# VectorE's loop of two tiles written out in both steps of a graph kernel

## The edit

VectorE's loop over the pairs of frames becomes ten copies in a row, in both steps; the semaphore values and the addresses in them are constants. The instructions that compute, and their order, stay as they are. TensorE, ScalarE, GpSimd and SyncE keep their loops.

```diff
                 for f in range(4):
                     frame(f, f % 2, taken=f)
-                with loop(v, 2, HALF - 1) as j:
+                for j in range(2, HALF - 1):
                     frame(2 * j, 0, taken=3)
                     frame(2 * j + 1, 1, taken=3)
                 frame(T - 2, 0, taken=3)
```

## The program it belongs to

```python
for s in range(STEPS):                       # 2 steps
    Q, K = Xa @ W1, Xa @ W3
    logits = Q @ W2 @ K.T                    # 3327 x 3327
    # per row: keep the largest softmax weights until their sum reaches 0.9 (top-p), renormalise
    A = softmax(where(keep, logits, -inf), axis=1)
    Xf = Rf @ Xf                             # adjacency, rows normalised
    Xb = Rb @ Xb                             # adjacency, normalised by column sums
    Xa = A @ Xa
    Z = Z + (Xf @ U1[s] + Xb @ U2[s] + Xa @ U3[s])
Y = X + Z                                    # then layernorm with gamma, beta
```

## The kernel as it stood

| | |
|---|---|
| median of 3 runs | 3252.26 us (3248.95 to 3257.82) |
| profiled execution | 3258.55 us, span 3255.7 us |
| busy share | TensorE 82%, VectorE 75%, ScalarE 57%, GpSimd 17% |
| step 0, a looped frame (913.19 to 946.35) | 33.16 us; VectorE busy 28.44, TensorE 26.27, ScalarE 25.70 |
| step 1, 1600 to 1643 | VectorE busy 35.23 of 43 us, TensorE 37.85, ScalarE 32.09 |
| DMA of instructions | 44 + 42 packets, 0.72 + 0.34 MB |

### Its profile

The page is one execution under the profiler, slowest core; times in us unless marked ns, Lnnn a source line. Parts: engine busy times, 40 slices in busy tenths (PEclk is TensorE's granted clock), DMA queues, the critical chain, the costliest instruction groups (busy, mean ns, idle before and its releaser), DMA issues.

```text
span 3255.7 us, 60969 instructions
## 1 busy us (share of the span) xinstructions
PE 2681.9 (82%) x19762; PEld 1950.4 (60%) x19762; DVE 2430.1 (75%) x5883; ACT 1871.7 (57%) x1852; POOL 560.1 (17%) x1211
## 2 busy tenths in 40 slices
PE   0648878888888529899888898988599998999899
PEld 0336656666666215555555555555388887888788
DVE  4478888888887477888878878887867776777565
ACT  1467777777875367777777777775232222333333
POOL 0043332333331022222112222221000000000000
PEclk9979999999999759999999999999899999999999
DMA  4022323223232102222222222222523333555565
GB/s 153 32 85 100 119 99 109 103 93 118 99 118 80 42 7 70 70 73 77 70 74 77 67 72 66 76 78 76 179 86 125 116 120 116 168 164 166 176 215 164
DMA packets 205110, 333.58 MB, mean 102 GB/s; under 512 B 93664, under 2 KB 151776, under 8 KB 205024
## 3 DMA queue, kind: packets, MB, share of 16 engines
q1 hardware_dynamic: 205024, 332.51, 31.9%
HBM read 240.84 MB, written 60.95 MB: 93 GB/s over the span
## 4 chain that ended last, share of the span: by engine, by line
issue 36%; PE 30%; DVE 16%; POOLq 7%; DVEq 4%; ACT 3%; POOL 1%; ACTq 1%; DMA 1%; SPq 1%
PE acc L1577 4%; PE acc L1579 4%; PE acc L1578 4%; PE acc_z L1577 3%; PE acc_z L1579 3%; PE acc_z L1578 3%; DVE pb L1031 3%; DVE cand L1037 2%; DVE late L1031 1%; DVE a_l L821 1%; POOLq L532 1%; DVEq L1123 1%; PE acc_p L1582 1%; PE acc_p L1583 1%; PE acc L1582 1%
## 5 line engine op out<-in xcount | busy, mean ns | idle before, releaser
L1577 PE MATMUL acc<-m0h,a_h 128*128 128x257 f16 (+1 forms) x1352 | 378.2, 280 | 34.3 <-issue 28.3
L1529 PE MATMUL acc_p<-m0h,pt 128*128 128x257 f16 x1352 | 379.9, 281 | 0.5 <-ACTq L664 0.5
L1579 PE MATMUL acc<-m0h,a_l 128*128 128x257 f16 (+1 forms) x1352 | 377.8, 279 | 0.0
L1531 PE MATMUL acc_p<-m0h,pt 128*128 128x257 f16 x1352 | 376.7, 279 | 0.0
L1578 PE MATMUL acc<-m0l,a_h 128*128 128x256 f16 x1352 | 376.0, 278 | 0.0
L1530 PE MATMUL acc_p<-m0l,pt 128*128 128x256 f16 x1352 | 375.2, 278 | 0.0
L1577 PE MATMUL acc<-wide,a_h 128*128 128x512 f16 (+1 forms) x1014 | 354.6, 350 | 8.2 <-DVE wide L1373 8.2
L1578 PE MATMUL acc<-wide,a_h 128*128 128x512 f16 (+1 forms) x1014 | 353.8, 349 | 0.0
L1579 PE MATMUL acc<-wide,a_l 128*128 128x512 f16 (+1 forms) x1014 | 353.2, 348 | 0.0
L654 ACT ACTIVATE pt<-acc 128x512 f16<-128x512 f32 (+1 forms) x416 | 225.8, 543 | 171.2 <-PE acc L1506 94.0
L698 ACT ACTIVATE dump<-e,minus_one 128x3327 f16<-128x3327 f32 x104 | 318.9, 3066 | 3.0
(11 more groups left out here) (333 smaller groups left out, 7005.7 us busy)
## 6 DMA issues: line engine op xcount, KB each, us to landing
a<-adj_t SPq DMA_DIRECT2D x104, 832.0 KB, 4.7
pt<-adj_t SPq DMA_DIRECT2D x52, 832.0 KB, 4.5
da_h<-a_h SPq DMA_DIRECT2D x52, 416.0 KB, 2.4
da_l<-a_l SPq DMA_DIRECT2D x52, 416.0 KB, 3.3
a_h<-da_h SPq DMA_DIRECT2D x52, 416.0 KB, 3.3
a_l<-da_l SPq DMA_DIRECT2D x52, 416.0 KB, 3.9
a<-adj_n SPq DMA_DIRECT2D x26, 832.0 KB, 4.6
pt<-adj_n SPq DMA_DIRECT2D x26, 832.0 KB, 4.6
```

The lines of the kernel that those rows point to most:

```text
L1529: mm(acc_p[:, 0:D + 1], ph, m0h[:, kt, 0:D + 1], start=kt == 0, stop=False)
L1531: last = mm(acc_p[:, 0:D + 1], pl, m0h[:, kt, 0:D + 1], start=False, stop=kt == T - 1)
L1577: mm(acc[:, 0:width], wh, mh, start=(pass_no > 1 and kt == 0), stop=False)
L1579: last = mm(acc[:, 0:width], wl, mh, start=False, stop=final)
```

## Forecast, written ahead of the run

It took step 0 as bound by a two-frame cycle through VectorE, ScalarE and GpSimd, and step 1's VectorE as waiting for GpSimd's level. 3252 - 2 (step 0) - 1 (TensorE's bank waits) gave about 3249 us, range 3238 to 3259.

## Timing with the edit

The kernel needs nearly the same time, 0.45% less.

The changed kernel takes 3236.42 us (median of 5 runs, 3233.72 to 3239.35) against 3249.6 us before (5 runs, 3246.96 to 3257.82): a ratio of 0.9955, interval 0.9939 to 0.997. On a later occasion the changed kernel took 3236.57 us beside 3253.35 us before, a ratio of 0.9947 (0.9931 to 0.9964).

The account below looks back on a forecast made before the run.

Parts of the forecast that it names:

- step 1 hides the saving: Step 1: VectorE waits 3 us a frame for GpSimd's level; saving a few tenths of a microsecond there only lengthens this wait.
- TensorE may wait a little less for the logits' banks: TensorE's waits for the logits' banks: slightly shorter with the change, counted at most 1 us.
- a cycle of two frames through GpSimd's column sum: Step 0: only VectorE's stretch from threshold pass to next logits counts, 0.20 us once in two frames, 2 us over 20 frames.
- The forecast's other side: Step 0: written-out code fetched anew brings 0.33 us holes twice a frame, 13 us, giving 3265 us; slower given 0.09.

## Looking back

### Why the prediction was wrong

The main cause: in step 1, VectorE's loop made TensorE's wait for the logits some 0.3 us longer; behind that wait TensorE's granted clock fell from 1.00 to 0.50 for a short stretch in many frames, and such a fall made the next frame some 45.1 us long instead of 42.5. (A frame is one tile's turn, from VectorE's threshold pass of that tile to the next one; the loop holds frames 4 to 23 of the 26 in each step.) Of these frames of step 1, 7 were long before and 1 after, the others did not become shorter (42.53 us before, 42.61 after), and step 1 went from 1082.6 to 1069.2 us. With the loops kept and TensorE given 1.9 us of needless products in that wait, there was 1 long frame and step 1 took 1070.0 us, although VectorE's logits came as late as before.

- The forecast said that step 1 hides the saving, since VectorE waits 3 us a frame for the level that GpSimd works out. This step failed. The wait is there before and after (2.9 and 2.8 us a time), but it was taken as proof that nothing ahead of it matters. VectorE also takes the logits out of their banks and so hands the banks back to TensorE, 34 us behind the threshold pass, and that handover, not the wait for the level, had no room. With the loop written out in step 1 alone, the kernel took 3237.43 us against 3254.19: the whole gain.
- The forecast said that TensorE may wait a little less for the logits' banks, worth at most 1 us. The place was named, the price was wrong: step 1 gave 13.4 us in the two traces. The sum of these waits did not even fall (31.6 us before, 33.9 after, in the stretch from 1250 to 2200 us). What counted was how long a single wait was. In the trace of before, 13 of the 20 looped frames have such a wait of 1.8 to 2.4 us, and 8 of the 13 were followed by a fall; after, the waits were 1.2 to 1.85 us, and a single one was. With an addition put back that delays the logits by 0.22 us, there were 4 long frames, and the ratio to the kernel before was 0.9977; with 288 columns cut from a pass of VectorE and the loops kept, there were 2, and it was 0.9956.
- For step 0 the forecast had a cycle of two frames through GpSimd's column sum, in which only the stretch behind the threshold pass counts: 0.20 us once in two frames, 2 us in all. The runs agree with the mechanism, and the size was small. That stretch became 0.33 us shorter (21.10 to 20.77 us on average), which once in two frames makes 3.3 us, and frames 4 to 23 gave 671.8 - 668.0 = 3.8 us. The 0.20 us came from a written-out frame at the step's start, where the stretch took 20.89 us, longer than in most later ones, and the 33.15 us a frame from a short one (33.59 on average). No run tested the cycle by itself, and step 0 has falls of the clock too, 21 in these frames before and 17 after; what they cost there is not known.
- The forecast's other side was that written-out code could bring holes of 0.33 us twice a frame. Single holes of that size occur, but the packets of instructions rose from 42 to 96 and the kernel became faster. On the contrary, with step 0 alone written out two holes of 0.2 us in each pass of step 1's loop, which was kept, disappeared.
- The clock stood in the trace of before: there a frame of 42.72 us with a mean granted clock of 0.96 is followed by one of 45.16 us at 1.00. The forecast read step 1 from a sum of waits and from a stretch (1600 to 1643 us) that lies in one long frame, and had no term for it.

The Trainium skill ("TensorE: Matmul & The Clock Gate", the section "Part 1: The HAM clock gate (the "warmup" mystery)") says that "the default state is throttled, and activity releases the throttle", with 1.2 and 2.4 GHz as the two states. The trace agrees with that: 0.50 behind the wait, 1.00 again once TensorE has worked on. In its section "HAM oscillation — how this bites in real kernels", the same page of the Trainium skill describes waits in a loop that let the clock fall again in every pass. Here not every pass did so: 7 frames of 20 came out long.

What stays open: why some waits of 2.15 us were followed by a fall and others not (where a wait happens to lie in time may decide it), and why step 0's code changes the holes in step 1's loop; neither was tried.

### What to carry to other kernels

Where TensorE is nearly full, read the frames one by one with their granted clock before summing waits: two lengths of frame (42.5 and 45.1 us here), the longer behind a frame at 0.96, can mean that a short wait of TensorE costs more than its length. Then a few tenths of a microsecond on another engine, ahead of the handover that TensorE waits for, can be worth more than their sum (0.33 us in 20 frames is 6.6 us, step 1 gave 13.4), and an engine's slack at one of its waits says nothing of its other handovers. If the wait can't be shortened, needless products in it may do nearly as well (ratio 0.9964 here).

### What the hardware showed unexpectedly

- Waits of TensorE of only 1.8 to 2.4 us were followed by a granted clock of 0.50, in 8 of 13 cases; a fall cost about 2.6 us in the next frame (45.1 against 42.5 us on average).
- VectorE's queue of instructions fetched more than twice the packets (96 against 42), and the frames that were not long took 42.61 us on average against 42.53.
- A loop of unchanged code lost its two holes of 0.2 us when the code ahead of it grew.
